# A threshold search in expert routing: linear state, bf16 products, key copies on two engines

**Trace summary.** One profiled execution on the slowest core, in us unless ns is written; L12 is line 12 of the kernel. 1 busy time (PEld: TensorE's weight loads), 2 busy tenths in 40 slices (PEclk: granted clock), 3 DMA queues, 4 the chain that ended last, 5 costly groups with the idle time before them and its releaser, 6 DMA issues. The chain is left out here.

```text
span 1486.6 us, 37473 instructions
## 1 busy us (share of the span) xinstructions
PE 1283.3 (86%) x14259; PEld 897.4 (60%) x14259; DVE 898.6 (60%) x2433; ACT 796.1 (54%) x1572; POOL 729.7 (49%) x1348
## 2 busy tenths in 40 slices
PE   5999999889999996217899347999999999999957
PEld 2678888748888885213677223655666566565535
DVE  5656666456666665680233265777777777767552
ACT  3556666546666563000322164777777777777643
POOL 1667767427777760017145414555655555565500
PEclk9999999999999997559899766999999999999979
DMA  7620000062000000711255358877776666666300
GB/s 222 97 43 2 2 2 2 2 131 41 3 2 2 2 2 1 268 64 55 57 112 89 65 119 242 253 226 214 225 207 195 196 191 201 191 196 189 112 1 29
DMA packets 116476, 158.02 MB, mean 106 GB/s; under 512 B 15480, under 2 KB 102392, under 8 KB 114880
## 3 DMA queue, kind: packets, MB, share of 16 engines
q1 hardware_dynamic: 109512, 150.74, 35.7%
q0 software_dynamic: 6784, 4.87, 2.4%
HBM read 87.73 MB, written 67.83 MB: 105 GB/s over the span
## 5 line engine op out<-in xcount | busy, mean ns | idle before, releaser
L354 DVE CUSTOM_DVE_ANT_0 t_Z<-t_psS,a0b_L 128x1024 f32<-128x1024 f32 x256 | 312.0, 1220 | 134.6 <-issue 116.5
L403 ACT ACTIVATE t_Pt<-t_psT 128x512 f32<-128x512 f32 x512 | 278.4, 597 | 196.6 <-PE t_psT L294 195.7
L372 POOL TENSOR_SCALAR t_Z<-t_Z,t_m 128x1024 f32<-128x1024 f32 x256 | 286.7, 1120 | 0.0
L835 ACT ACTIVATE t_Pt<-t_psT 128x512 f32<-128x512 f32 x384 | 215.6, 597 | 131.6 <-PE t_psT L655 65.6
L294 PE MATMUL t_psT<-idf,t_Z 128*128 128x128 f32 x2048 | 272.0, 277 | 0.0
L294 PEld LDWEIGHTS t_psT<-idf,t_Z 128*128 128x128 f32 x2048 | 238.9, 142 | 48.9 <-issue 10.9
L729 DVE TENSOR_REDUCE t_mm<-t_psS 128x1 f32<-128x640 f32 (+1 forms) x256 | 219.0, 856 | 76.3 <-PE t_psS L628 60.3
L628 PE MATMUL t_psS<-a1b_KT,a1b_QT 72*128 72x512 bf16 (+3 forms) x672 | 206.4, 336 | 2.3 <-DVE t_mm L730 2.2
L283 PE MATMUL t_psS<-a0b_KT,a0b_QT 72*128 72x512 bf16 x512 | 155.4, 385 | 5.5 <-PEq L78 3.3
L810 POOL TENSOR_SCALAR t_Zb<-t_Zb,t_neg 128x384 f32<-128x384 f32 (+1 forms) x256 | 138.9, 559 | 6.6
L642 PE MATMUL t_psT<-idf,t_Zb 128*128 128x128 f32 x704 | 135.5, 283 | 0.3 <-ACT t_Pt L835 0.3
(11 more groups left out here) (349 smaller groups left out, 1698.5 us busy)
## 6 DMA issues: line engine op xcount, KB each, us to landing
t_A<-relative_rows SPq DMA_DIRECT2D x192, 192.0 KB, 3.0
relative_rows<-t_rows SPq DMA_DIRECT2D x172, 192.0 KB, 2.3
relative_rows<-hT SPq DMA_DIRECT2D x84, 192.0 KB, 2.4
t_A<-relative_rows SPq DMA_DIRECT2D x64, 128.0 KB, 2.7
a1b_QT<-query_parts SPq DMA_DIRECT2D x24, 192.0 KB
x_B<-in_b SPq DMA_DIRECT2D x1, 4096.0 KB
x_A<-in_a SPq DMA_DIRECT2D x1, 4096.0 KB
a0b_QT<-query_parts SPq DMA_DIRECT2D x6, 576.0 KB
```

The lines of the kernel that those rows point to most:

```text
L354: nc.vector.tensor_tensor_reduce(out=Z[:, j, :], in0=psS[:, u % 2, :], in1=L[:, qt, :], scale=1.0, scalar=3e38, op0=ALU.add, op1=ALU.min, ...
L372: nc.gpsimd.tensor_scalar(Z[:, j, :], Z[:, j, :], -1.0, m[:, j:j + 1], ALU.mult, ALU.add).then_inc(s_sub, 1)
L403: nc.scalar.activation(Pt[:, g % 2, j, half * (N // 2):(half + 1) * (N // 2)], psT[:, half_item(u, half) % RR, :], ACT.Exp).then_inc(s_exp, 1)
L835: nc.scalar.activation(Pt[q % PR], psT[:, unit_item(G, i) % RR, :], ACT.Exp).then_inc(s_exp, 1)
```

**Timings so far.**

| what | value |
|---|---|
| median of 3 runs, us | 1492.23 |
| lowest, highest, us | 1483.85, 1494.73 |
| profiled execution, its own time, us | 1488.45 |
| profiled execution, span, us | 1486.6 |
| busy, share of the span: TensorE, VectorE, ScalarE, GpSimd | 86%, 60%, 54%, 49% |
| 595 to 616.2 us: TensorE, VectorE busy; granted clock | 7.55 us, 11.57 us; 0.50 |
| 616.2 to 650.6 us (the search) | 5.85 us, 26.23 us; 0.50 |
| 650.6 to 662 us | 1.49 us, 9.12 us; 0.50 |
| 662 to 715 us (the scatters) | 35.35 us, 8.77 us; 0.79 |

**Computes.**

```python
logits = jnp.einsum('th,eh->te', h, router_weight)
probs = jax.nn.softmax(logits.astype(jnp.float32), axis=-1)
topk_probs, selected = jax.lax.top_k(probs, TOPK)
topk_probs = topk_probs / jnp.maximum(topk_probs.sum(-1, keepdims=True), EPS)
...
capacity = max(1, math.ceil(CAP_FACTOR * A / NUM_EXPERTS))
weight_order = jnp.argsort(-flat_weights, stable=True)
grouped_order = jnp.argsort(flat_experts[weight_order], stable=True)
...
slot = jnp.arange(A) - offsets[se]
keep = slot < capacity
sw = jnp.where(keep, sw, 0.0)
...
dispatch = jnp.where(keep, se * capacity + slot, FC)
expert_inputs = jnp.zeros((FC + 1, DMODEL), x.dtype).at[dispatch].set(h[st])
```

**Change tried.** The stages after the second keep, in the two columns of `at`, the next threshold of each row and its base, and one instruction after each product updates both; what it needs beside the product is computed from constants while the product runs. The constants are made on GpSimd at the start of the phase. The operands of the ten products (`ok`, `hot`, `blk`) become bf16. The row that an expert keeps in the first two stages is found by one instruction in place of three. ScalarE copies pieces 1 and 3 of `col`, VectorE 0 and 2. A copy of the probabilities and the second masking of `cand` are dropped.

```diff
-        ok, thr, cnt, hot, lo, unit, step, tmp = (ph.sb(n, [P, 1]) for n in "ok thr cnt hot lo unit step tmp".split())
+        thr, cnt, lo = (ph.sb(n, [P, 1]) for n in "thr cnt lo".split())
+        ok, hot = ph.sb("ok", [P, 1], BF16), ph.sb("hot", [P, 1], BF16)
...
-                own(v.tensor_copy(cand[:], p[:]))
                 for k in range(TOPK):
-                    one = pick[:, k]
+                    one, rest = pick[:, k], cand if k else p
...
-                    own(v.scalar_tensor_tensor(out=cand[:], in0=one, scalar=-4.0, in1=cand[:], op0=ALU.mult, op1=ALU.add))
+                    if k == 0:
+                        own(v.scalar_tensor_tensor(out=cand[:], in0=one, scalar=-4.0, in1=p[:], op0=ALU.mult, op1=ALU.add))
...
-                for c in range(4):
+                for c in (0, 2):
                     dve.wait_ge(s_col, c + 1)
                     own(v.tensor_copy(col[:, c * 512:(c + 1) * 512], wideT[c]))
-                for st in range(STAGES):
-                    if st == 0:
-                        own(v.tensor_copy(thr[:], jfac[:, 0:1]))
-                    elif st == 1:
-                        own(v.tensor_tensor(thr[:], lo[:], jfac[:, 1:2], ALU.mult))
-                    else:
-                        shift = 2.0 ** -4 if st < STAGES - 1 else 2.0 ** -3
-                        if st == 2:
-                            own(v.tensor_scalar(step[:], lo[:], shift, None, ALU.mult))
-                        else:
-                            own(v.tensor_scalar(step[:], step[:], shift, None, ALU.mult))
-                        own(v.scalar_tensor_tensor(out=thr[:], in0=step[:], scalar=onehot0[:, 0:1], in1=lo[:], op0=ALU.mult, op1=ALU.add))
-                    own(v.tensor_scalar(junk[:], col[:], thr[:, 0:1], None, ALU.is_ge, ALU.add, accum_out=cnt[:, 0:1]))
+                dve.wait_ge(s_colx, 2)
+                def count(limit):
+
+                    own(v.tensor_scalar(junk[:], col[:], limit, None, ALU.is_ge, ALU.add, accum_out=cnt[:, 0:1]))
                     v.tensor_scalar(ok[:], cnt[:], float(CAP), None, ALU.is_ge).then_inc(s_ok, 1)
 
-                    dve.wait_ge(s_n, 2 * st + 1 if st < 2 else st + 3)
-                    if st < 2:
-
-                        own(v.tensor_scalar(hot[:], psN[:, 0:1], onehot0[:, 0:1], -1.0, ALU.subtract, ALU.add))
-                        own(v.tensor_scalar(hot[:], hot[:], 0.0, None, ALU.is_equal))
-                        v.tensor_tensor(hot[:], hot[:], thr[:], ALU.mult).then_inc(s_ok, 1)
-                        dve.wait_ge(s_n, 2 * st + 2)
-                        own(v.tensor_copy(lo[:], psN[:, 0:1]))
-                    else:
-                        own(v.tensor_scalar(tmp[:], psN[:, 0:1], -1.0, None, ALU.add))
-                        own(v.scalar_tensor_tensor(out=lo[:], in0=tmp[:], scalar=step[:, 0:1], in1=lo[:], op0=ALU.mult, op1=ALU.add))
-                v.tensor_copy(thrw[:], spread(lo[:], [P, P])).then_inc(s_thr, 1)
+                def largest(n, limit):
+
+                    dve.wait_ge(s_n, n)
+                    v.scalar_tensor_tensor(out=hot[:], in0=psN[:, 0:1], scalar=j1[:, 0:1], in1=limit, op0=ALU.is_equal, op1=ALU.mult).then_inc(s_ok, 1)
+                    dve.wait_ge(s_n, n + 1)
+
+                count(jfac[:, 0:1])
+                dve.wait_ge(s_const, 3 + 3 * STEPS)
+                largest(1, jfac[:, 0:1])
+                own(v.tensor_tensor(thr[:], psN[:, 1:2], jfac[:, 1:2], ALU.mult))
+                count(thr[:, 0:1])
+                largest(3, thr[:, 0:1])
+                own(v.tensor_tensor(at[:, 0:1], psN[:, 1:2], first[:], ALU.mult))
+                own(v.tensor_copy(lo[:], psN[:, 1:2]))
+                for k in range(STEPS):
+                    count(at[:, 0:1])
+                    if k == 0:
+                        own(v.tensor_tensor(steps[:], own_step[:], spread(lo[:], [P, STEPS]), ALU.mult))
+                        own(v.tensor_tensor(nexts[:].rearrange("p k a -> p (k a)"), next_step[:].rearrange("p k a -> p (k a)"), spread(lo[:], [P, 2 * STEPS]), ALU.mult))
+                        own(v.tensor_tensor(at[:, 1:2], lo[:], first_base[:], ALU.mult))
+                    own(v.tensor_tensor(goal[:], nexts[:, k], spread(at[:, 1:2], [P, 2]), ALU.add))
+                    dve.wait_ge(s_n, 5 + k)
+                    own(v.scalar_tensor_tensor(out=at[:], in0=spread(psN[:, 0:1], [P, 2]), scalar=steps[:, k:k + 1], in1=goal[:], op0=ALU.mult, op1=ALU.add))
+                v.tensor_copy(thrw[:], spread(at[:, 0:1], [P, P])).then_inc(s_thr, 1)
...
                 nc.scalar.activation(p[:], p[:], ACT.Exp).then_inc(s_exp, 1)
+                for c in (1, 3):
+                    act.wait_ge(s_col, c + 1)
+                    nc.scalar.activation(col[:, c * 512:(c + 1) * 512], wideT[c], ACT.Copy).then_inc(s_colx, 1)
...
-                        nc.tensor.matmul(psN[:, 0:1], blk[:], hot[:], start=True, stop=True).then_inc(s_n, 1)
+                        nc.tensor.matmul(psN[:, 1:2], blk[:], hot[:], start=True, stop=True).then_inc(s_n, 1)
...
+                g.tensor_scalar(j1[:], jcol, 1.0, 1.0, ALU.mult, ALU.add).then_inc(s_const, 1)
+                g.tensor_scalar(first[:], jcol, STEP_SIZES[0], 1.0, ALU.mult, ALU.add).then_inc(s_const, 1)
+                g.memset(first_base[:], 1.0 - STEP_SIZES[0]).then_inc(s_const, 1)
+                for k in range(STEPS):
+                    g.memset(own_step[:, k:k + 1], STEP_SIZES[k]).then_inc(s_const, 1)
+                    g.tensor_scalar(next_step[:, k, 0:1], jcol, STEP_SIZES[k + 1], 0.0, ALU.mult, ALU.add).then_inc(s_const, 1)
+                    g.memset(next_step[:, k, 1:2], -STEP_SIZES[k + 1]).then_inc(s_const, 1)
                 pool.wait_ge(s_init, 32)
...
-    blk, below, ones = sb("blk", [P, P]), sb("below", [P, P], BF16), sb("ones", [P, P], BF16)
+    blk, below, ones = sb("blk", [P, P], BF16), sb("below", [P, P], BF16), sb("ones", [P, P], BF16)
```

More of the change, by code:

```diff
@@ L34 @@
 FAR = 1e30
+STAGES = 8
+STEPS = STAGES - 2
+STEP_SIZES = [2.0 ** -(4 * k + 4) for k in range(STEPS - 1)] + [2.0 ** -23, 0.0]
 F32 = mybir.dt.float32
@@ L906, in sparse_experts @@
         col, junk = ph.sb("col", [P, TOK]), ph.sb("junk", [P, TOK])
-        ok, thr, cnt, hot, lo, unit, step, tmp = (ph.sb(n, [P, 1]) for n in "ok thr cnt hot lo unit step tmp".split())
+        thr, cnt, lo = (ph.sb(n, [P, 1]) for n in "thr cnt lo".split())
+        ok, hot = ph.sb("ok", [P, 1], BF16), ph.sb("hot", [P, 1], BF16)
+        steps, nexts = ph.sb("steps", [P, STEPS]), ph.sb("nexts", [P, STEPS, 2])
+        goal, at = ph.sb("goal", [P, 2]), ph.sb("at", [P, 2])
         thrw, thrt = ph.sb("thrw", [P, P]), ph.sb("thrt", [P, E])
@@ L938, in sparse_experts @@
             ph.sem(n) for n in "own exp arg wide col ok n thr cmp pre kept place".split())
+        s_colx = ph.sem("colx")
         s_l, s_larg, s_lexp, s_sc, s_mm, s_w12 = (ph.sem(n) for n in "l larg lexp sc mm w12".split())
@@ L943, in sparse_experts @@
         s_t, s_h, s_pg, s_sg, s_ye, s_o, s_oe, s_add = (ph.sem(n) for n in "t h pg sg ye o oe add".split())
-        rev, jfac, onehot0, blk, sub, ones, sel16 = (con[n] for n in "rev jfac j blk below ones sel16".split())
+        rev, jfac, jcol, blk, sub, ones, sel16 = (con[n] for n in "rev jfac j blk below ones sel16".split())
+        j1, first, first_base = (ph.sb(n, [P, 1]) for n in "j1 first first_base".split())
+        own_step, next_step = ph.sb("own_step", [P, STEPS]), ph.sb("next_step", [P, STEPS, 2])
+        s_const = ph.sem("const")
         idf, dump, slot0, again = con["idf"], con["dump"], con["slot0"], con["again"]
-        STAGES = 8
         ph.sems.append(s_init)
@@ L998, in _ @@
                 own(v.tensor_tensor(p[:], p[:], ew(r), ALU.mult))
-                own(v.tensor_copy(cand[:], p[:]))
                 for k in range(TOPK):
-                    one = pick[:, k]
-                    own(v.reduce_max(r[:], cand[:], AX))
-                    own(v.tensor_tensor(one, cand[:], ew(r), ALU.is_equal))
+                    one, rest = pick[:, k], cand if k else p
+                    own(v.reduce_max(r[:], rest[:], AX))
+                    own(v.tensor_tensor(one, rest[:], ew(r), ALU.is_equal))
                     own(v.tensor_tensor(one, one, spread(rev[:].unsqueeze(1), full), ALU.mult))
```

**After the run.** Change in run time: -0.5%.

| | before | after |
|---|---|---|
| median of 20 runs each, us | 1487.96 | 1481.22 |
| lowest, highest, us | 1482.85, 1494.73 | 1476.21, 1486.39 |
| ratio, 95% interval | | 0.995, 0.9936 to 0.9964 |
| profiled execution, own time and span, us | 1488.45, 1486.6 | 1482.26, 1480.5 |
| first routing instruction to first scatter, us | 61.44 | 52.93 |

The kernel is 0.5% faster, 6.7 us between the medians; the interval is 5.4 to 9.5 us of 1488. The routing chain (from VectorE's first maximum over the logits to GpSimd's first scatter) became 8.51 us shorter in the profiled executions.

A forecast was written before the change was run, and what follows sets the result against it. The prediction took one serial routing chain on VectorE, with TensorE answering, to set the time where the change acts; its terms summed to 8.1 us off 1492.2, giving 1484.1 us, between 1475 and 1492.

The forecast's parts named there:

- One microsecond of the chain is one of the kernel: Serial routing chain up to GpSimd's first scatter: time taken out comes off the kernel's end nearly one for one.
- Instructions taken out: Routing search: 3.4 us from five steps, 0.2 the last, 1.5 the opening stages, 0.6 dropped candidate copy and second masking.
- the one preparing instruction (`goal`) beside each product: Search steps other than the first: one instruction done while the product runs, claimed hidden, so costing nothing.
- The products: Ten search products on TensorE: fp32 0.58 us each, bf16 0.29, so 2.9 us saved.
- the four preparing instructions in the first of the six later stages: First search step: 0.9 us of preparation, some 0.4 hidden by the bf16 product, so 0.5 us comes back.
- ScalarE's copies: Key copies moved to ScalarE: counted as nothing, since the last piece still waits for the transposes and is then copied.
- The clock: Experts' stretch: granted clock 0.79 instead of 0.94 adds 22 us, kernel 1506 us; slower by over 1% had chance 0.04.

**Why the prediction was right, and which terms were off.**

The main cause of the 0.5% is the routing chain: eight counts and what stands between them run one behind the other on VectorE and TensorE, the first scatter waits for the last of them, and the change made this chain 8.51 us shorter (61.44 to 52.93 us in the profiles). Of these, 4.88 us come from the instructions taken out and 3.63 us from the products in bf16. The medians, 1487.96 and 1481.22 us of 20 runs each, differ by 6.7 us, with an interval of 5.4 to 9.5 us.

**One microsecond of the chain is one of the kernel.** This was the ground of the prediction, and for a longer chain it is shown. With every count issued twice in the kernel before, the chain grew by 19.10 us and the kernel from 1491.36 to 1510.35 us, a ratio of 1.0128 (1.011 to 1.0145, or 16 to 22 us). If later stages had taken part of a shift back, as the first pair of traces seemed to say (8.5 us in the chain, 6.1 in the span), it would have been 1.0092. The same addition to the changed kernel made its chain 18.81 us longer and gave 1.0068 against before (1.0045 to 1.0091); that interval holds both readings. For the shorter chain of the change, the interval of 5.4 to 9.5 us holds 8.51 as well as 6.1.

**Instructions taken out.** The prediction counted 5.7 us: three small instructions fewer in each of the first five of the six later search stages, one in the sixth, seven in the two opening stages, two over the candidates. With the whole change made, except that the products stayed in fp32, the chain fell by 4.88 us. The count was right; the size was 0.8 us high. Half of that is a step of the prediction that failed: the one preparing instruction (`goal`) beside each product was called hidden, and it is not quite. In that run it is 0.90 us from the flag `ok` to the instruction that uses the product, in each of the six later stages, where the kernel before, without `goal`, has 0.83. With the products in bf16 it is 0.51 us with `goal` and 0.44 without, so 0.07 us a stage in both.

The Trainium skill, on "VectorE: DVE Perf Modes" under "The TRN2 errata — SBUF-src ops pay a fixed extra latency per instruction", charges VectorE's instructions on SBUF operands a fixed cost each. The trace agrees: an instruction of two tensors takes 0.16 us on one column and 0.29 on 128. So removing an instruction over 128 columns saves some 0.29 us, and cutting it to one column would save 0.13, an estimate from these two.

**The products: the term that was mis-sized.** The prediction took 0.29 us a product, 2.9 us in all, from a bf16 product over 128 columns. With the ten products of the kernel before put in bf16 and nothing else changed, the chain fell by 3.96 us, 0.40 us each: the one-column bf16 product takes 0.19 us, not 0.29, and VectorE's wait fell from 0.68 to 0.28 us. Less 0.33 us for the four preparing instructions in the first of the six later stages (0.5 was forecast), the products are worth 3.63 us in the change, against 2.4 net of that preparation in the prediction. So one term was 0.8 us too high and the other 1.2 too low; that the sum of 8.1 us came near the 8.51 measured in the chain is partly luck.

**ScalarE's copies.** They were counted as nothing, and that held. With all four key copies of the changed kernel back on VectorE the chain was 53.01 us, 0.08 longer. The transposes on TensorE bring the last piece, and either engine copies it behind them.

**The time itself.** Forecast was 1484.1 us, from a median before of 1492.23 us of three runs; over 20 runs that median is 1487.96. So the forecast started 4.3 us too high and took 1.4 us more off than the medians show, which leaves it 2.9 us above the 1481.22 measured. The chain's 8.5 us lies within the interval of the difference, so the runs do not tell 6.7 from 8.5.

**The clock.** The prediction's way to end slower was a lower clock in the experts' stretch, at 22 us. It did not come: over 140 us from the first transposes on, the granted clock was 0.93 before and 0.91 after, and the stretch from there to the band copy behind the experts (`a_EBT`) became 1.11 us longer. Where this 1.11 us comes from can be followed in part. The clock rose from its lower to its upper level later after the experts' start. Before, TensorE's rows of the experts:

```profile
715.02 1.17 PE L1239 MATMUL x_psG<-x_he,x_WG 128*128 128x320 f32 x2
716.02 0.70 PE L1238 MATMUL x_psP<-x_he,x_WP 128*128 128x320 f32 x2
...
719.50 0.71 PE L1212 MATMUL x_psA<-idf,x_xe 128*128 128x128 f32 x5
...
791.85 0.76 PE L1212 MATMUL x_psA<-idf,x_xe 128*128 128x128 f32 x5
```

After:

```profile
708.55 1.27 PE L1253 MATMUL x_psP<-x_he,x_WP 128*128 128x320 f32 x2
709.62 0.93 PE L1254 MATMUL x_psG<-x_he,x_WG 128*128 128x320 f32 x2
710.38 0.70 PE L1253 MATMUL x_psP<-x_he,x_WP 128*128 128x320 f32 x2
...
712.78 0.71 PE L1227 MATMUL x_psA<-idf,x_xe 128*128 128x128 f32 x5
...
785.79 0.77 PE L1227 MATMUL x_psA<-idf,x_xe 128*128 128x128 f32 x5 [0.60 <-DMA x_xe<-expert_rows]
```

A pair of products takes 1.27 us at a granted clock of 0.50, the lower level (1.2 GHz), and 0.70 at 1.00, the upper (2.4 GHz). The first at 0.70 starts 6.5 us behind the first transposes before and 8.4 us after. In the other five profiles it starts 7.2 to 8.2 us behind them, and it is 7.5 us both with the longest chain (80.54 us) and with one of 56.56 us, so no relation to the change shows. The Trainium skill, on "TensorE: Matmul & The Clock Gate" under "What's actually happening", says that the number of matmuls run before the rise differs from run to run of one kernel; these profiles, of different kernels with the same experts, are in line with that and do not prove it.

By the second expert's transposes the kernel after is 0.82 us behind (10.78 us from the first transposes, against 9.96 before). But the lag does not stay: it is 0.50 us at the fifth expert's and 1.48 at the seventh's, where the matmuls waited 0.60 us for a load of expert rows; the row of before shows no wait there. So the later rise is not the whole account of the 1.11 us, and how much of the rest is chance is open. In the profile with the products in fp32 the lag was 0.49 us after the rise and 1.41 at the end, at a rise of 7.5 us.

**What to carry to other kernels.**

Where a search or a scan runs as one chain over two engines, count the instructions between a result and the next long operation: on one column each cost about 0.2 us here, and one computed beside the other engine's work cost 0.07 us, until there were more of them than the wait could hide. Small exact values (here flags of 0 or 1 and powers of two) can go through TensorE in bf16, which here cut VectorE's wait for a one-column product from 0.68 to 0.28 us. When a gain in one stage seems to shrink on the way to the end, lengthen that stage by a known amount and time it, before believing in a give-back: here a signal of 19 us told what one of 7 us could not.

**What the runs showed of the hardware.**

- An fp32 product of one column against a 128x128 block took 0.58 us in two records and a bf16 one 0.19 us, both at a granted clock of 0.50; for the bf16 one I had expected 0.29 us.
- The untouched attention ahead of the routing took from 599.53 to 605.72 us over the seven profiles. This 6 us is as large as the gain, and so a single run cannot judge it.
- The search went from 34.25 to 26.56 us, and its mean DMA rate went from 239 to 319 GB/s: the loads ran as fast as before (382 to 389 GB/s from 616 to 635 us in both kernels) and only filled more of a shorter stretch. The counts beside them stayed at 2.35 us each.
